# Up pass of a macaron layer: rounding moved one slot, x scaled on GpSimd, tables and casts issued later

**Profile.** How to read it: one execution, slowest core, us unless ns; L and a number is a source line. 1 busy time by engine, 2 the same in 40 slices (tenths; PEclk the granted TensorE clock), 3 DMA queues, 4 the chain that set the end, 5 groups by cost and what they waited for, 6 DMA issues and landing times.

```text
span 1688.0 us, 26528 instructions; the slowest of 8 cores (1673.8 to 1688.0 us)
## 1 busy us (share of the span) xinstructions
PE 1396.4 (83%) x8800; PEld 761.7 (45%) x8800; DVE 1143.2 (68%) x1534; ACT 777.4 (46%) x997; POOL 299.5 (18%) x349
## 2 busy tenths in 40 slices
PE   0367779888885975888799999964799999999996
PEld 0223334444443432445566666631345554455553
DVE  6877676777656976973567677642676767767663
ACT  4774555777643432431555555531334334343341
POOL 4541213555410000010122222111000000000000
PEclk9979989999997988999899999986899999999998
DMA  6454325568545998524222211164001010010100
GB/s 203 141 179 144 113 71 180 169 206 283 159 164 127 253 256 241 198 98 188 76 76 76 76 64 51 51 234 165 1 27 50 26 50 26 25 51 26 39 13 25
DMA packets 53332, 194.09 MB, mean 115 GB/s; under 512 B 6032, under 2 KB 8336, under 8 KB 49360
## 3 DMA queue, kind: packets, MB, share of 16 engines
q1 hardware_dynamic: 48816, 183.76, 32.1%
q0 software_dynamic: 4384, 8.65, 3.5%
HBM read 135.50 MB, written 65.54 MB: 119 GB/s over the span
## 4 chain that ended last, share of the span: by engine, by line
PE 53%; DVE 21%; issue 10%; DMA 5%; ACT 5%; POOL 4%; DVEq 1%; SPq 0%; ACTq 0%; POOLq 0%
PE psd L604 9%; PE psg L591 9%; PE psu L591 9%; PE psP L671 6%; PE psd L539 4%; DMA hin<-s_h 4%; POOL wl L1561 4%; PE psP L692 3%; DVE wbm L1210 3%; PE psg L513 3%; PE psu L513 2%; DVE bmh L1210 2%; PE psT L564 2%; PE psP L785 2%; ACT wl L910 1%
## 5 line engine op out<-in xcount | busy, mean ns | idle before, releaser
L513 PE MATMUL psg<-Wcg,xqT 128*128 128x512 bf16 (+1 forms) x768 | 186.1, 389 | 31.0 <-DVE hc L1275 24.9
L1561 POOL TENSOR_TENSOR wl<-wl,wiv 128x1024 f32<-128x1024 f32 (+1 forms) x68 | 177.3, 2608 | 183.2 <-DVE wiv L1216 183.2
L591 PE MATMUL psg<-Wg,xqT 128*128 128x512 bf16 (+1 forms) x768 | 170.7, 366 | 1.4 <-ACT xqT L1027 1.4
L513 PE MATMUL psu<-Wcu,xqT 128*128 128x512 bf16 (+1 forms) x768 | 170.2, 365 | 0.0
L591 PE MATMUL psu<-Wu,xqT 128*128 128x512 bf16 (+1 forms) x768 | 168.6, 362 | 0.0
L539 PE MATMUL psd<-Wd,hqT 128*128 128x512 bf16 x704 | 166.9, 400 | 0.0
L604 PE MATMUL psd<-Wd,hqT 128*128 128x512 bf16 x704 | 156.1, 382 | 1.4 <-ACT hqT L1040 1.4
L1275 DVE TENSOR_TENSOR hc<-sg,psu 128x512 f32<-128x512 f32 x96 | 61.1, 639 | 112.0 <-ACT sg L947 80.2
L513 PEld LDWEIGHTS psg<-Wcg,xqT 128*128 128x128 bf16 x768 | 74.9, 103 | 112.8 <-issue 58.7
L487 PE MATMUL psT<-ident,wq 128*128 128x128 bf16 x528 | 44.5, 233 | 88.5 <-DVE wq L1228 71.5
L917 ACT ACTIVATE hin<-hin,carry 128x1536 int32<-128x1536 int32 (+1 forms) x32 | 47.0, 1469 | 151.6 <-DVE hin L1222 151.6
(11 more groups left out here) (136 smaller groups left out, 2518.5 us busy)
## 6 DMA issues: line engine op xcount, KB each, us to landing
hin<-s_h SPq DMA_DIRECT2D x16, 1408.0 KB, 12.9
s_h<-hc SPq DMA_DIRECT2D x80, 256.0 KB, 4.1
xin<-x SPq DMA_DIRECT2D x32, 512.0 KB, 7.2
wl<-wgate SPq DMA_DIRECT2D x22, 512.0 KB, 4.5
wl<-wup SPq DMA_DIRECT2D x22, 512.0 KB, 4.7
wl<-wdown SPq DMA_DIRECT2D x16, 512.0 KB, 5.1
s_x<-xin SPq DMA_DIRECT2D x16, 512.0 KB, 7.6
xl<-s_x SPq DMA_DIRECT2D x16, 512.0 KB, 4.2
```

The lines of the kernel that those rows point to most:

```text
L513: m = t.matmul(ps[n % 2][:, 0:mw], xqT0[i][:, kk * 128:(kk + 1) * 128], Wc[w][c % 3][:, kk * mw:(kk + 1) * mw], start=(kk == 0), stop=(kk ...
L591: m = t.matmul(ps[n % 2][:, 0:mw], xT[:, kk * 128:(kk + 1) * 128], z["W" + w][:, DK * m0 + kk * mw:DK * m0 + (kk + 1) * mw], start=(kk == ...
L1561: done(g.tensor_tensor(wb(x), wb(x), over16(iv, nb), ALU.mult), name + "_scaled", *key)
```

**Timings so far.**

| what | value |
|---|---|
| median of the runs | 1689.59 us (1689.21 to 1690.89) |
| the profiled execution | 1689.9 us, span of its slowest core 1688.0 us |
| PE, DVE, ACT, POOL busy | 83%, 68%, 46%, 18% of the span |
| granted TensorE clock, mean of the slowest core | 0.94 |
| DMA share 540 to 640 us, 640 to 680 us | 1.02 to 1.03, 0.79 |
| chain of waits: PE, DVE, issue, DMA | 53%, 21%, 10%, 5% |

**Task.**

```python
def fp4_quant_dequant(x):
    xb = x.reshape(shape[:-1] + (shape[-1] // 16, 16))
    scale = maximum(max(abs(xb), axis=-1, keepdims=True) / 6.0, 1e-12)
    idx = searchsorted(_MID, abs(xb / scale))
    return (_GRID[idx] * sign(xb) * scale).reshape(shape)
def fp4_linear(x, w):
    return einsum('bsk,nk->bsn', fp4_quant_dequant(x), fp4_quant_dequant(w))
def ffn(x, w_gate, w_up, w_down):        # inner width 2816
    h = silu(fp4_linear(x, w_gate)) * fp4_linear(x, w_up)
    return fp4_linear(h, w_down)
x = x + 0.5 * ffn(layernorm(x), w_gate, w_up, w_down)
x = x + attention(layernorm(x), Wq, Wk, Wv, Wo, Wg1, Wg2, gamma, beta)
x = x + 0.5 * ffn(layernorm(x), w_gate, w_up, w_down)
```

**Change tried.** GpSimd multiplies the x tile by the inverse scale in the up pass, where VectorE did it, and ScalarE then lowers and rounds it with two activations, as for the weights, in place of one. From slot 4 on ScalarE rounds the pieces of the slot before, and from slot 6 on x also one slot later, together with the norm of the next x tile. Of the constant tables only the identity is loaded at the start; the others are issued at slot 70. The attention weights are cast in 32 loads of one row block, spread over twelve steps of the down pass, where four whole loads were issued at its third step; the down weights are stored in 16 slices in place of 8. In the down pass the transposes of the next tile stand in front of the two halves of the matmuls, and no more all ahead of them.

```diff
+XROUND = {s + (s >= 6): t for s, t in XSTEP.items()}
+def rounds_in(s):
+    return pieces_in(s) if s < LEAD else range(0) if s == LEAD else pieces_in(s - 1)
 def sync_program(y):
-        for name, dst, src in (("ident", ...), ("p128t", ...), ("mask4", ...), ("cosr", ...),
-                               ("sinr", ...), ("gb", ...), ("bmask", ...)):
-            landed(y.dma_start(out=dst[:], in_=src), "ld_" + name)
 def up_traffic(y):
         load_w(2)
+        landed(y.dma_start(out=ident[:], in_=dident), "ld_ident")
         for s in range(SLOTS):
+            if s == 70:
+                for name, dst, src in (("p128t", ...), ("mask4", ...), ("cosr", ...),
+                                       ("sinr", ...), ("gb", ...), ("bmask", ...)):
+                    landed(y.dma_start(out=dst[:], in_=src), "ld_" + name)
 def down_traffic(y):
-            if k < 8:
-                ks = slice(k * FFI, (k + 1) * FFI)
+            if k < NT:
+                ks = slice(k * FFI // 2, (k + 1) * FFI // 2)
                 landed(y.dma_start(out=s_w["d"][:, ks], in_=Wd0[:, ks]), "st_w")
 def down_tensor(t):
-        def h_turn(i):
-            t.wait_ge(*at("hq_made0", i, "A"))
-            turn0(t, ("h", i, 0), hq0, 0, 8)
-            t.wait_ge(*at("hq_made0", i, "B"))
-            turn0(t, ("h", i, 1), hq0, 8, 8)
-            turn0(t, ("h", i, 2), hq0, 16, 6)
-        h_turn(0)
+        def h_turn(i, qs):
+            for q in qs:
+                t.wait_ge(*at("hq_made0", i, "AB"[q > 0]))
+                turn0(t, ("h", i, q), hq0, 8 * q, 8 if q < 2 else 6)
+        h_turn(0, (0, 1, 2))
         for i in range(NT):
-            if i + 1 < NT:
-                h_turn(i + 1)
             t.wait_ge(*at("turned_out0", TURN0[("h", i, 2)]))
             for hf in range(2):
+                if i + 1 < NT:
+                    h_turn(i + 1, ((0, 1), (2,))[hf])
                 for kk in range(NKI):
 def up_scalar(s):
-            if k in XSTEP:
-                t = XSTEP[k]
+            if k in XROUND:
+                t = XROUND[k]
                 if 0 <= t + 1 < NT:
-                    round_bits(s, xn0[(t + 1) % 2][:], "x0", t + 1)
+                    lower_round(s, xn0[(t + 1) % 2][:], "x0", t + 1)
-            for i in pieces_in(k):
+            for i in rounds_in(k):
                 lower_round(s, wl[i % 5][:, 0:WPIECES[i][3]], "w", i)
 def up_vector(v):   # inverse_x
-            block_scale(v, "x0", xn0[i % 2][:], 64, bmx0, shx0[i % 2], ivx0, i)
+            block_inverse(v, "x0", xn0[i % 2][:], 64, bmx0, shx0[i % 2], ivx0, i)
 def up_pool(g):
+                if 0 <= t + 1 < NT:
+                    scale_blocks(g, xn0[(t + 1) % 2][:], ivx0, 64, "x0", t + 1)
 def down_pool(g):
-                for n in "qkvo":
-                    landed(g.dma_start(out=aw[n][:].rearrange("p (k c) -> p k c", c=DM),
-                                       in_=dw[n].rearrange("(k p) c -> p k c", p=128)),
+            if 3 <= k < 15:
+                g.wait_ge(*at("hq_made0", k - 2, "B"))
+                for j in range((k - 3) * 8 // 3, (k - 2) * 8 // 3):
+                    n, r = "qkvo"[j // 8], j % 8
+                    landed(g.dma_start(out=aw[n][:, r * DM:(r + 1) * DM], in_=dw[n][rows(r), :]),
                            "ld_a" + n)
```

More of the change, by code:

```diff
@@ L355, in up_traffic @@
         for s in range(SLOTS):
+            if s == 70:
+                for name, dst, src in (("p128t", p128t, dp128), ("mask4", mask4, dmask),
+                                       ("cosr", cosr, dcos), ("sinr", sinr, dsin),
+                                       ("gb", gb, dgb), ("bmask", bmask, dbmask)):
+                    landed(y.dma_start(out=dst[:], in_=src), "ld_" + name)
             t = XSTEP.get(s, -2)
```

**Estimate beforehand.** With no engine full, a chain through ScalarE's in-order wait for VectorE's scaling was taken to set the up pass's period; VectorE bounds the down pass. Terms of 35, 8, 4 and 15 us sum to 62: 1628 us, range 1597 to 1660.

**Effect.** Run time went down by 2.8%.

The changed kernel took 1642.6 us against 1689.8 us for the kernel before, medians over the same chips; the ratio is 0.972 (95% interval 0.9708 to 0.9733), a gain of about 47 us, 2.8%. The profiled execution took 1643.2 us, and the span of its slowest core was 1641.7 us.

A forecast was written before the change was run, and what follows sets the result against it.

The forecast's parts named there:

- largest term: Up pass, slots 8 to 36: seven periods of four slots, each about 5 us shorter, 35 us in all.
- The period of the up pass: Slots 8 to 36: rounding a slot later breaks ScalarE's loop; period 23.7 us falls to about 18.7, 35 us in all.
- VectorE's relief: Up pass period: VectorE loses two scalings of 1.23 us, from about 17.2 us busy to 14.7; no separate gain given.
- The rest of the up pass, from slot 36 on: TensorE is busy 45.15 of 50 us; of the open tenth over some 200 us, 8 us come back.
- the open tenth: Up pass from slot 36: TensorE's idle share over some 200 us, of which 8 us were counted back.
- The lead: Start of kernel: tables moved away from the first loads and a lighter VectorE give 4 us.
- The down pass: VectorE waits 28.0 us for hidden tiles, mostly while casts saturate DMA; slices should return about 15 us.
- The order of the turns: Down pass: the new order alone gives nothing, as VectorE is the bound there.
- The strongest case for the other side: Spread bytes delay hidden loads about 5 us each, up pass gains nothing: about 1720 us; chance of slower 0.05.

**Why the range held and its largest term did not.**

The kernel became 47 us faster, 1689.8 to 1642.6 us. The forecast was 62 us and 1628 us, as a sum of four terms, with 1597 to 1660 us as the range. The direction and the range held; of the terms, the largest came out at a sixth, and the others somewhat larger than forecast. So the range held by its width and not by the sum: the largest term missed by 29 us, of which the others gave 13 back.

The main cause of the gain is twofold. In the up pass ScalarE rounds one slot behind, so that its in-order queue no longer waits inside a slot for a scaling. With the rounding put back into its own slot alone, about 30 us of the gain went (0.9895 of the time before, against 0.972). That is more than the 18.4 us that the change gained between the first and the last of VectorE's products of silu and up (slots 5 and 100), since GpSimd's scaling of x, without the later slot, costs time. In the down pass, the casts and the stores of the down weights go out in smaller pieces over more steps, so that hidden tiles land sooner. With both put back, about 18 us went (0.9828).

**The period of the up pass: forecast 5 us less in each of seven periods of four slots (8 to 36), 35 in all; measured 1.3 less in a period, and 5.7 in all between the first product (slot 5) and that of slot 37.** (At slot 29 it had been 10.8; about 5 are given back behind it, where TensorE is nearly full, transposes one tile of x and one weight piece more than before, and has a granted clock of 0.94 against 1.00.) The mechanism named, rounding a slot later, was right. The failed step is the claim that a period would then fall to about 18.7 us because no engine is full at that level. It set busy times against the period (TensorE about 15.5 us, VectorE 14.7, ScalarE 13.5) and took the loop that was removed for the only one. The norm of the next x tile moved with the rounding, behind ScalarE's copies out of PSUM and behind the two passes over x, and VectorE's block maxima wait for that norm. The waits of the changed kernel between 120 and 235 us (total, times, longest) show the loop: the maxima wait for the norm, TensorE for VectorE's weight grids, and the copies of the weights, 34.2 us in two groups, for TensorE's transposes.

```profile
DVE bmx L1215 <- ACT xn L971: 35.5, 10, 5.6
...
PE psT L494 <- DVE wq L1233: 23.8, 5, 4.8
ACT Wcu L941 <- PE psT L494: 20.5, 3, 6.9
...
ACT Wcg L941 <- PE psT L494: 13.7, 2, 6.9
```

It takes 22.4 us a period. With the norm alone moved ahead of the copies and of the two passes the period fell to 18.0 us and the kernel took 0.9581 of the time before, 23 us less than the changed kernel. So the level that the busy times had suggested was there, and the loop over the norm stood in front of it.

**VectorE's relief: counted in the forecast as part of that fall, worth nothing.** With x scaled on VectorE again and the rounding still a slot behind, the kernel took 0.9714 of the time before, the same as the change, and VectorE's waits for the norm were 24.1 us in place of 35.5. Busy time taken from an engine that waits for another is not time gained. The move is not free either: with the rounding in its own slot, GpSimd's 2.73 us scaling of x stands in the chain, and the period is 25.3 us, 1.6 more than before the change.

**The rest of the up pass, from slot 36 on: forecast 8; measured 12.7** from slot 37 to the last product (250.0 us before, 237.4 after). It is the later slot again: with the rounding in its own slot and all else as changed, that stretch took 252.5 us. TensorE was busy nine tenths of it before (45.15 of 50 us), so the open tenth was about 25 us, and half of it came.

**The lead (the slots ahead of the first product): forecast 4; measured 6.0.** The first weight's block maxima start at 7.97 us, where they started at 15.92 behind the constant tables. No run changed the tables alone, but the first product stays early without the lighter VectorE (86.3 us with x scaled on VectorE again) and without the later slot (85.2 us with the rounding in its own slot), against 92.8 before and 86.8 with the whole change. That leaves the tables as the likely source.

**The down pass: forecast 15; measured 21** on the slowest cores, and about 17 on the median of the eight (244.2 us before, 227.4 after). VectorE's waits for hidden tiles fell from 28.0 to 6.4 us. The forecast put them down to the casts; the runs show that the casts share the blame with the stores of the down weights. Put back alone, the casts cost about 6 us and so do the stores; together they cost 18, and the waits are 29.4 us. The loads' time from issue to landing (least, median, most; hidden tiles in the down pass) shows why, first before the change and then after it:

```profile
DMA to landing us min/median/max: 6.9/14.1/30.8
```

```profile
DMA to landing us min/median/max: 6.8/10.9/18.3
```

A load has about one VectorE step to land, 13.0 us or more where that step itself waited, since three buffers cover it; what lies over that is a wait. The same tile shows both parts at work: the load of the eleventh hidden tile landed in 18.3 us in the changed kernel, in 21.4 with the casts whole, in 24.2 with the stores whole, and in 30.8 with both. The DMA share says where the work went: between 660 and 700 us it rose from 0.51 to 0.75, and between 580 and 620 it stayed full, at 1.03 and 1.04.

The casts are issued from GpSimd's queue and the loads from SyncE's, and the casts slow the loads all the same. The Trainium skill, "DMA: Bandwidth & Descriptors", section "Issuing engines are not separate DMA queues", says that transfers run on the same 16 DMA engines and interleave whichever engine started them; the trace agrees, as with the casts alone put back whole the slowest hidden tile took 23.9 us to land in place of 18.3.

**The order of the turns: forecast nothing; nothing found.** With both DMA parts put back and the new order kept, the waits were back at 29.4 us, and the down pass took 249 us against 250 before. VectorE's undisturbed step is 13.0 us with either order. The order was not put back beside the sliced transfers.

**The strongest case for the other side did not come.** It had the spread casts delay every hidden load by 5 us, and GpSimd's scaling and ScalarE's second pass take the whole gain of the up pass, for about 1720 us in all. The loads that VectorE had to wait for fell from six to three. GpSimd's scaling held ScalarE up only where the rounding stood in its own slot (50.3 us of waits between 120 and 235 us); in the changed kernel ScalarE waits for no scaling there.

**What to carry to other kernels.**

When a wait in an in-order queue is moved out of the way, list what else the edit moves with it, and follow that around its own loop: here the norm went along behind the copies, and held a period at 22.4 us that is 18.0 without it. Busy times say how far a stretch can fall, not how far a change will bring it; a trace of the new waits does. For a load with a fixed allowance (here one step of 13.0 us), spread every transfer that shares its engines: here either of two bursts cost about 6 us alone, and both together 18.

**What the runs showed of the hardware.**

VectorE's grids and GpSimd's scalings get in each other's way. In the kernel with the norm ahead of the copies, a grid of x on VectorE took 2.77 us, where others take 1.16, when GpSimd's scaling had started just before it:

```profile
175.51 2.77 DVE L1238 SCALAR_TENSOR_TENSOR xq<-xn,shx 128x1024 bf16<-128x1024 bf16 x1 [0.39 <-ACT xn L917]
...
184.59 1.16 DVE L1238 SCALAR_TENSOR_TENSOR xq<-xn,shx 128x1024 bf16<-128x1024 bf16 x1
```

```profile
175.26 1.94 POOL L1571 TENSOR_TENSOR xn<-xn,ivx 128x1024 f32<-128x1024 f32 x1 [0.42 <-DVE ivx L1226]
...
184.82 2.72 POOL L1571 TENSOR_TENSOR xn<-xn,ivx 128x1024 f32<-128x1024 f32 x1 [0.42 <-DVE ivx L1226]
```

GpSimd ends at 177.20 us, and VectorE 1.08 us later, about the length of an undisturbed grid. Where VectorE starts first, at 184.59 us, it is not held, and GpSimd's scaling takes 2.72 us in place of 1.94. The Trainium skill, "SBUF — State Buffer", section "Who interferes with whom", says that a VectorE instruction with two inputs in SBUF contends with a GpSimd instruction that reads SBUF, that the port pair which the two share is an exclusive lock, and that the order of issue decides who blocks; the trace agrees in both orders.
